# Waiting bank by bank: scores and the values' two PSUM banks in a float32 attention block

### What does this kernel compute?

```python
# x: 8 x 512 x 256, W_Q, W_K, W_V: 16 x 128 x 256, W_O: 16 x 256 x 128, all float32
h = layernorm(x) * (1 + ca) + sa
q = einsum('bsd,hed->bhse', h, W_Q)
k = einsum('bsd,hed->bhse', h, W_K)
v = einsum('bsd,hed->bhse', h, W_V)
scores = where(causal, -1e9, einsum('bhse,bhme->bhsm', q, k) / sqrt(128))
z = einsum('bhsm,bhme->bhse', softmax(scores), v)
x = x + ga * einsum('bhse,hde->bsd', z, W_O)
...   # layer norm, routed and shared experts, residual
```

### What does the change do?

Ahead of tile 2 the scores of an even step waited until both halves of the values had left their banks (`v_split` at `i`). Now tile 2 waits for the first half (`before`, which is `i - 1` there), and tile 1, the last of the four, waits for the second half. The waits on the layer norm's transposes (`ht32_ready`) and on the gates (`gate_copied`) are divided in the same way.

```diff
-            def scores(i, h, b, first):
+            def scores(i, h, b, before, first):
                 pe.wait_ge(qk_split, i * 2 + 2)
                 if not first or h >= 1:
                     pe.wait_ge(s_masked, i * NT)
                 for t in S_ORDER:
-                    if t == 2:
+                    if t in (2, 1):
                         if h % 2 == 0 and not (first and h == 0):
-                            pe.wait_ge(v_split, i)
+                            pe.wait_ge(v_split, before if t == 2 else i)
                         if h == TURN_AT + 1:
-                            pe.wait_ge(ht32_ready, b * DC + 2 * DC)
+                            pe.wait_ge(ht32_ready, b * DC + DC + (1 if t == 2 else 2))
                         if first and h - 1 in GATES_AT:
-                            pe.wait_ge(gate_copied, 2 * GATES_AT.index(h - 1) + 2)
+                            pe.wait_ge(gate_copied, 2 * GATES_AT.index(h - 1) + (1 if t == 2 else 2))
                     width = P * (t + 1)
...
             def step(i, h, b, n, before, first=False, last=False):
-                scores(i, h, b, first)
+                scores(i, h, b, before, first)
```

### Where does the old version spend its time?

How to read it: one execution, slowest core, us unless ns; L and a number is a source line. 1 busy time by engine, 2 the same in 40 slices (tenths; PEclk the granted TensorE clock), 3 DMA queues, 4 the chain that set the end, 5 groups by cost and what they waited for, 6 DMA issues and landing times. The chain is left out here.

```text
span 1675.6 us, 30580 instructions
## 1 busy us (share of the span) xinstructions
PE 1566.2 (93%) x9464; PEld 1365.8 (82%) x9464; DVE 1128.2 (67%) x2996; ACT 914.4 (55%) x1905; POOL 1003.9 (60%) x979
## 2 busy tenths in 40 slices
PE   7999999999999999999999999999999799999997
PEld 5788888888888888888888888888888667777776
DVE  5576666667665666676667666766666477777776
ACT  4665555555655565556555655565565354444432
POOL 3886677667666766676767677767766422223221
PEclk9999999999999999999999999999999999999999
DMA  6544545444444544444445444444454321111101
GB/s 239 176 151 128 174 137 165 134 142 136 148 129 138 165 128 130 151 151 126 143 127 156 126 150 140 151 127 138 146 159 129 97 76 38 38 38 38 38 25 39
DMA packets 170135, 207.94 MB, mean 124 GB/s; under 512 B 12023, under 2 KB 167678, under 8 KB 169726
## 3 DMA queue, kind: packets, MB, share of 16 engines
q1 hardware_dynamic: 169982, 206.12, 39.2%
HBM read 113.80 MB, written 92.27 MB: 123 GB/s over the span
## 5 line engine op out<-in xcount | busy, mean ns | idle before, releaser
L326 POOL TENSOR_SCALAR probs<-probs,inv_sum 128x512 f32<-128x512 f32 (+3 forms) x512 | 264.8, 538 | 359.7 <-DVE inv_sum L554 359.7
L403 ACT ACTIVATE probs<-probs,neg_max 128x512 f32<-128x512 f32 (+3 forms) x512 | 283.1, 554 | 281.1 <-DVE neg_max L547 280.9
L313 POOL TENSOR_TENSOR pt_lo<-pt_lo,pt_hi 128x1280 fp32r<-128x1280 f32 x128 | 377.5, 2949 | 11.4 <-ACT pt_hi L378 11.2
L547 DVE CUSTOM_DVE_ANT_0 probs<-psum,mask 128x512 f32<-128x512 f32 (+3 forms) x512 | 226.3, 485 | 63.9 <-PE psum L600 61.6
L600 PE MATMUL psum<-kt_hi,qt_hi 128*128 128x512 f32 (+3 forms) x512 | 176.4, 344 | 66.0 <-DVE v_lo L573 51.7
L523 DVE STREAM_TRANSPOSE blocks<-probs 128x384 f32<-128x384 f32 (+2 forms) x640 | 236.0, 415 | 1.5 <-POOL probs L326 1.5
L378 ACT ACTIVATE pt_hi<-pt_lo 128x1280 fp32r<-128x1280 f32 x128 | 162.9, 1272 | 87.0 <-DMA pt_lo<-p_dram 86.4
L600 PE MATMUL psum<-ht_hi,ws_hi 128*128 128x512 f32 x512 | 202.2, 395 | 0.0
L600 PE MATMUL psum<-ht_lo,ws_hi 128*128 128x512 f32 x512 | 202.1, 395 | 0.0
L600 PE MATMUL psum<-ht_hi,ws_lo 128*128 128x512 f32 x512 | 201.3, 393 | 0.0
L529 DVE TENSOR_TENSOR z_lo<-psum,z_hi 128x512 fp32r<-128x512 f32 x128 | 87.6, 685 | 140.9 <-ACT z_hi L384 140.6
(11 more groups left out here) (151 smaller groups left out, 3990.9 us busy)
## 6 DMA issues: line engine op xcount, KB each, us to landing
p_dram<-blocks SPq DMA_DIRECT2D x128, 640.0 KB, 3.1
pt_lo<-p_dram SPq DMA_DIRECT2D x512, 160.0 KB, 3.0
xin<-in_x SPq DMA_DIRECT2D x8, 512.0 KB, 4.5
xres<-in_x SPq DMA_DIRECT2D x8, 512.0 KB, 5.0
x_dram<-y SPq DMA_DIRECT2D x8, 512.0 KB, 4.1
xin<-x_dram SPq DMA_DIRECT2D x8, 512.0 KB, 3.9
xres<-x_dram SPq DMA_DIRECT2D x8, 512.0 KB, 4.3
wqk<-in_wqk SPq DMA_DIRECT2D x1, 3584.0 KB, 18.2
```

Of the source, the lines that this page charges most:

```text
L313: pool.tensor_tensor(flat[1], flat[1].bitcast(F32), flat[0], ALU.subtract).then_inc(pt_split, 1)
L326: pool.tensor_scalar(row, row, inv_sum[:, t:t + 1], 1.0, ALU.mult, ALU.mult).then_inc(p_norm, 1)
L403: act.activation(row, row, ACT.Exp, bias=neg_max[:, t:t + 1], scale=-1.0, accum_out=row_sum[:, t:t + 1]).then_inc(p_exp, 1)
L547: dve.tensor_tensor_reduce(out=probs[:, tile_at(t):tile_at(t + 1)], in0=psum[:, S_BANK[t], S_COL[t]:S_COL[t] + width], in1=mask[:, SEQ - w ...
```

### What were the times without the change?

| | |
|---|---|
| time, median of 3 runs | 1683.14 us (1681.99 to 1685.11) |
| the profiled execution's own time | 1677.38 us |
| its span | 1675.6 us |
| TensorE matmuls busy | 1566.2 us (93%) |
| VectorE busy | 1128.2 us (67%) |
| ScalarE busy | 914.4 us (55%) |
| GpSimd busy | 1003.9 us (60%) |

### Faster or slower?

The kernel now needs 2.6% less time.

The kernel after takes 1637.14 us (median of 4 runs, 1634.72 to 1642.33) against 1682.57 us before in the same series: ratio 0.9741, 95% interval 0.9721 to 0.976, a gain of 45.4 us. The profiled executions have spans of 1675.6 and 1636.4 us, which is 39.2 us apart and not 45.4: the one before took 1677.38 us, less than any of the four timed runs.

The account below looks back on a forecast made before the run. TensorE was taken to set the attention's pace, busy 1299.77 of 1380 us. Stalls of 65 us, less 12 coming back, plus 3 from ht and gates, made 56 us: 1628 us expected, between 1618 and 1644.

Parts of the forecast that it names:

- Its mechanism: Even steps, before tile 2: the 384- and 128-wide scores need only the first v_lo and start 0.88 us earlier, covering the second.
- What the stall costs: First 384-wide score matmul of each of 63 even steps: 1.04 us each, 65 us in all.
- idle time in the record: Before the first 384-wide score matmul: a mean recorded stall of 0.82 us at each of 63 even steps.
- hidden overlap: Same stall: about 0.16 us each that the record hides (0.88 against 0.72).
- restart: Same stall: about 0.06 us each for the matmul's restart (404 against 342 ns).
- What comes back: At the 256-wide scores: about 0.2 us a pair of heads may be lost again, 12 us in all.
- VectorE follows TensorE: In the attention: VectorE, ScalarE and GpSimd, busy 58 to 67%, follow TensorE, so nearly all 56 us are on the path.
- The other two waits: ht and gates, releasers of the same matmul row: 6.5 us of idle time, of which 3 was counted as gain.
- The strongest way to the other side: Whole stall moves to the 256-wide scores, each pair paying a second 0.06 us restart: 1687 us; chance of slower 0.02.

### Why the gain was right in kind and somewhat smaller than forecast

The forecast was 1628 us, a gain of 55 us (its sum, 56, gives 1627); the change gained 45.4 (1682.57 to 1637.14 us). Its mechanism held, two of its terms were off. Below, *delay at tile 2* is what TensorE waits between the last score matmul of tile 3 and the first of tile 2 beyond the ordinary 0.23 us, and a step is named by its head in the batch, 0 to 15.

**The main cause.** Before, tile 2's scores waited for v_lo of both halves, though they write only the first half's bank; TensorE lost 61.7 us so in the trace, over 63 even steps. With the wait divided, tile 2 starts without a delay in most steps, its scores and those of tile 0 take about 0.8 us, and the second v_lo is through, or nearly, when the 256-wide scores come up. The delay at tile 2 fell to 19.8 us, that at tile 1 rose from 0.4 to 2.9. With only the values' wait divided the kernel took 1645.56 us beside 1681.56: 36 of the 45 us.

**What the stall costs was sized rightly.** The forecast gave 1.04 us to each (idle time in the record, hidden overlap, restart), 65 us in all. Measured between the starts of matmuls it is 61.7 us; restart is another 4.3, by which the records of the first 384-wide matmuls became shorter in all (51.7 to 47.4 us). That makes 66.

**What comes back was put in the wrong place and sized too small.** The forecast took 12 us back at the 256-wide scores. There it was 2.5 us of delay and 1.9 of restart. But 19.8 us stayed at tile 2 itself, 17 of them in steps 8 and 12 of each batch; with 1.0 us less delay at the odd steps that makes 43 us, which is what the attention gained in the trace. The forecast's error was to take one even step (a step 4) for all 63: there the first v_lo is through 0.16 us after tile 3's scores begin; in the trace before it is 1.24 to 1.37 us in all steps 8 and 12, and after the change 1.6 us or more. It was to be read in the trace before, in any step 8.

**"VectorE follows TensorE" does not hold at steps 8 and 12.** The forecast took VectorE, busy 67%, to be no limit. But at the end of steps 6 and 10 VectorE does the next batch's layer norm work (the normalisation in step 6, the rests of the transposed input in step 10), and its first instruction ends only just after GpSimd's pt_lo (the rests of the probabilities, 2.95 us): 2.12 us instead of 0.40 for a normalisation of 256 columns, 2.79 instead of 0.68 for the rests. With that work cut to 16 columns the first instruction still took 2.00 and 2.22 us, the whole kernel 1629.16 us, and the delay of steps 12 went from 8.0 to 1.0 us (VectorE's work became 1.1 us shorter each time) while that of steps 8 went from 9.1 to 5.6 (0.5 us shorter). So the lateness is that of this work. The same cut in the kernel before gave 1676.11 us beside 1681.56, 5 us: the wait for the second half had covered most of this lateness, and dividing it laid it bare. Moved to GpSimd the work left steps 12 at 0.4 us of delay but made GpSimd late at steps 8 (10.9 us), 1638.13 us in all. Put ahead of VectorE's rests of the weighted values the normalisation met two GpSimd instructions instead of one, and the kernel took 1641.13 us. That the lateness at steps 8 would go if nothing met on GpSimd was not shown by any run; a place for the normalisation that meets no GpSimd instruction was not found.

**The other two waits were worth more than was counted.** The forecast counted 3 of the 6.5 us of idle time that the waits on the layer norm's transposes (ht) and on the gates had. With these two waits alone divided the kernel took 1674.32 us, 7.2 less than before. With the values' wait alone divided they grew from 6.5 to 10.9 us of idle time, and dividing them brought that to 5.7. So their own row shows only 0.8 us between before and after, and what they are worth shows only in the runs with one part divided.

**The strongest way to the other side did not come.** The forecast named one: the whole stall moves to the 256-wide scores, 1687 us. The second half of the values is late by 0.08 us there in more than half of the even steps and hardly at all in the others.

**Behind the attention the trace shows a small loss.** From the attention's last scores to the end the trace shows 363.6 us before and 367.3 after. It is 364.6 us with the values' wait alone divided and 370.9 with the layer norm work on GpSimd, so from one trace each it is not shown that the change costs these 3.7 us. The stretch at the hand-over to the second layer, before and after (length, busy times of PE, PEld, DVE, ACT, POOL, then granted clock):

```profile
1334.00:1366.00 32.00, 23.39 (x108) 16.17 (x108) 24.78 (x44) 17.66 (x22) 9.28 (x9) 0.95 0.26 83
```

```profile
1291.00:1323.00 32.00, 23.25 (x98) 16.30 (x97) 21.40 (x33) 16.36 (x20) 8.24 (x8) 0.84 0.26 83
```

TensorE's granted clock was 0.95 there before and 0.84 after, with the same busy time, and 10 matmuls fewer were done. The records go between the two levels, 2.4 and 1.2 GHz, and stand at the lower one for 10.2 of these 32 us after against 3.4 before. Why it was granted less is left open; the profile shows only that TensorE has gaps in this stretch in both kernels.

### What carries over to other kernels?

When two buffers are released by two instructions, wait for each where it is first written, and order the work so that the part on the first buffer lasts as long as the second release needs: here about 0.8 us of scores covered a second release up to 1.36 us behind the first, whose own release had come before tile 3's scores were through. Before sizing such a change, measure the first release in every phase of the loop, not in one: 16 of 63 places kept most of their wait. When an engine's instruction is now and then five times as long as usual, see what runs on its neighbour at its end.

### What did the runs show of the hardware?

Some instructions of VectorE stand still while one of GpSimd's runs, and others do not. A normalisation of 16 columns took 2.00 us when begun 0.98 us after the start of GpSimd's pt_lo, and 0.28 us otherwise; of 256 columns 2.12 against 0.40 us, and 3.04 us when begun 0.11 us after the start of a pt_lo of 3.00 us. Each of these ended 0.02 to 0.15 us after pt_lo. The record shows it as busy time of VectorE, not as a wait. The statistics (one input, 0.41 us) are not held up under a pt_lo, nor is v_lo (0.69 us under one, 0.68 otherwise). The Trainium skill has a rule for it in "SBUF — State Buffer", section "Who interferes with whom": VectorE and GpSimd share a pair of ports, whichever instruction comes first keeps it to its end, and an instruction of VectorE with two inputs in SBUF (beside one of GpSimd's that reads SBUF), or a tensor_scalar in a two-port mode, needs it. By that rule ht_lo should be held, the normalisation too if it runs in a two-port mode, and the statistics and v_lo (one input from PSUM) not, and the traces agree. The mode itself stands in no record; from 16 to 256 columns the normalisation takes 0.12 us more, 0.5 ns a column, where ht_lo takes 0.52 us more for 496 columns, 1.05 ns a column.

A normalisation of 128x256 took 1.21 us on GpSimd against 0.40 us on VectorE. Four of them, 4.83 us, are more than the 1.7 us that the meeting adds on VectorE, and with them on GpSimd the delay at steps 8 grew from 9.1 to 10.9 us.
